# A gated cross-attention and mixture-of-experts kernel: order of low halves in the second pass, a norm, a turn and heads on VectorE, and final products beside the last activations

**Profile.** One profiled execution on the slowest core, in us unless ns is written; L12 is line 12 of the kernel. 1 busy time (PEld: TensorE's weight loads), 2 busy tenths in 40 slices (PEclk: granted clock), 3 DMA queues, 4 the chain that ended last, 5 costly groups with the idle time before them and its releaser, 6 DMA issues.

```text
span 854.2 us, 23830 instructions
## 1 busy us (share of the span) xinstructions
PE 798.2 (93%) x9954; PEld 382.5 (45%) x9954; DVE 540.5 (63%) x965; ACT 671.7 (79%) x840; POOL 509.3 (60%) x391
## 2 busy tenths in 40 slices
PE   7977998786989998999799999999999999999996
PEld 2654666454655555433233343433434334433433
DVE  3999866547668787566366466565665664764443
ACT  3433554525667866789999999999999999999993
POOL 1263622405753453248478778778787787787774
PEclk9997999898999999999899999999999999999998
DMA  8890299981022221656555555555555555555551
GB/s 288 170 233 25 72 166 201 199 159 28 29 59 69 84 62 44 161 144 157 127 148 155 162 152 154 165 158 148 163 155 161 157 153 151 163 162 161 141 158 38
DMA packets 85026, 117.09 MB, mean 137 GB/s; under 512 B 13075, under 2 KB 65427, under 8 KB 84692
## 3 DMA queue, kind: packets, MB, share of 16 engines
q1 hardware_dynamic: 84920, 115.58, 51.8%
HBM read 101.32 MB, written 6.94 MB: 127 GB/s over the span
## 4 chain that ended last, share of the span: by engine, by line
PE 71%; ACT 12%; DVE 9%; POOL 3%; issue 3%; DMA 0%; POOLq 0%; ACTq 0%; SPq 0%; DVEq 0%
PE PB L734 22%; PE PA L722 16%; ACT WK L1378 8%; PE PT L722 7%; PE PB L543 7%; PE PA L526 5%; PE PB L744 2%; PE PT L619 2%; PE PB L583 2%; POOL WK L1411 2%; PE PA L487 2%; POOL SM L1405 1%; DVE SM L804 1%; DVE DC L914 1%; PE PB L472 1%
## 5 line engine op out<-in xcount | busy, mean ns | idle before, releaser
L1469 POOL TENSOR_TENSOR WK<-WK 128x512 f32<-128x512 f32 x240 | 321.9, 1341 | 114.2 <-DVE WK L1176 104.1
L1378 ACT ACTIVATE WK<-PA 128x1024 f32<-128x1024 f32 x349 | 360.8, 1145 | 9.1 <-PE PA L722 8.4
L734 PE MATMUL PB<-WK,EW 128*32 128x512 f32 x2048 | 265.4, 594 | 0.5 <-ACT WK L1378 0.5
L722 PE MATMUL PA<-RA,EW 98*32 98x512 f16 x2792 | 201.6, 381 | 1.4 <-ACT WK L1378 1.4
L1378 ACT ACTIVATE WK<-PT 128x1024 f32<-128x1024 f32 x163 | 187.9, 1153 | 1.1 <-PE PT L722 0.8
L722 PEld LDWEIGHTS PA<-RA,EW 98*32 98x32 f16 x2792 | 66.9, 95 | 156.9 <-issue 75.9
L1411 POOL TENSOR_TENSOR WK<-WK 128x512 f16<-128x512 f32 x64 | 91.6, 1446 | 74.6 <-ACT WK L1249 73.6
L1405 POOL TENSOR_TENSOR SM<-SM 128x4 f32<-128x4 f32 (+1 forms) x24 | 32.1, 1337 | 138.2 <-DVE SM L843 71.3
L722 PE MATMUL PT<-RA,EW 98*32 98x512 f16 x1304 | 99.3, 381 | 5.0 <-ACT WK L1378 5.0
L1246 ACT ACTIVATE WK<-PA,CV 128x512 f16<-128x512 f32 x64 | 44.0, 688 | 53.9 <-PE PA L526 52.9
L734 PEld LDWEIGHTS PB<-WK,EW 128*32 128x32 f32 x2048 | 61.7, 111 | 54.4 <-DVE WK L1176 1.4
(11 more groups left out here) (176 smaller groups left out, 1109.6 us busy)
## 6 DMA issues: line engine op xcount, KB each, us to landing
RA<-wpd SPq DMA_DIRECT2D x128, 134.1 KB, 5.7
W1h<-wtd SPq DMA_DIRECT2D x128, 128.0 KB, 2.7
DC<-wtd SPq DMA_DIRECT2D x128, 128.0 KB, 2.8
W2h<-wtd SPq DMA_DIRECT2D x128, 128.0 KB, 2.7
W2l<-wtd SPq DMA_DIRECT2D x128, 128.0 KB, 2.8
WK<-in_x SPq DMA_DIRECT2D x16, 512.0 KB, 3.8
RA<-DC SPq DMA_DIRECT2D x96, 64.0 KB, 2.0
out<-WK SPq DMA_DIRECT2D x16, 256.0 KB, 2.8
```

Source lines behind the costliest of these rows:

```text
L722: m = pe.matmul(pre(k)[32 * j:32 * j + 32, 512 * q:512 * q + 512], EW1[0:98, 128 * e + 32 * j:128 * e + 32 * j + 32], TS[0:98, h, 512 * b: ...
L734: m = pe.matmul(o[32 * q:32 * q + 32, :], EW2[:, 32 * e:32 * e + 32], hb[:, 512 * q:512 * q + 512], start=True, stop=True)
L1378: ac.activation(HB[n % NH][:, 1024 * p:1024 * p + 1024], pre(k)[:, :], ACT.Gelu, scale=1.0 / SC).then_inc(a_gelu, 1)
L1469: po_.tensor_tensor(AC[g], AC[g], PR[m % 3], ALU.add).then_inc(g_ac, 1)
```

**Starting point.**

- median of 3 runs: 858.41 us (855.7, 858.99, 858.41)
- profiled execution: 855.96 us, its span 854.2 us, mean granted clock 0.972
- busy, share of the span: PE 798.2 us (93%), ACT 671.7 (79%), VectorE 540.5 (63%), POOL 509.3 (60%)
- the chain that ended last: PE 71%, ACT 12%, DVE 9%, POOL 3%, issue 3%
- gelu L1378: 512 of about 1.15 us, one end every 0.9 us
- multiply L1176: 256 of 0.75 us
- addition L1469: 240 of 1.34 us

**Computes.**

```python
# first part: gated long convolution with two feed-forward blocks
z   = norm(ctx @ W_in + b_in) * g_ln + beta_ln
h   = silu(pe @ Wp1 + bp1) @ Wp2 + bp2          # the filter
c   = causal_convolution(exp(-t * exp(a)) * h, z)
xr  = ffn(norm(x); g1, be1, W1a, b1a, W1b, b1b) # norm, silu(y W + b) W' + b', + input
y   = ffn(xr * c;  g2, be2, W2a, b2a, W2b, b2b)
x   = x + tanh(g_xattn) * y
# second part: experts over heads of 32
t   = (norm(x) @ Wm + bm).reshape(-1, 32)       # 32768 heads
w   = softmax(t @ expert_emb)                   # 16 experts, the best two are used
e   = gelu(t @ W1[e] + b1[e]) @ W2[e] + b2[e]   # all 16 experts computed
out = x + tanh(g_ffn) * ((sum of the two w * e) @ Wo + bo)
```

**Patch.** VectorE's order ahead of the second pass changes: the low halves of turned block 0 move ahead of the shift of block 1, and the last `first_out` ahead of gate 2. In the steps of the second pass the low halves of heads go ahead of the shift of the third norm. POOL makes the first low part of the last first-pass block ahead of the power of `norm2(0)`. PE issues `up(0)` and `up(1)` ahead of the third turn of block 6. ACT no longer does the heads of blocks 6 and 7, nor norm and turn of block 7; VectorE does these in the loop (`heads_hi`, `last_norm`, `turn_hi`). The routing of block 1 goes to iterations 10 to 23. The final products of block 7 are parted by group `g`: those of group 0 stand ahead of `down(255)`, in PSUM banks that gelus have left (`FL`). The last addition and low half are VectorE's. The semaphores `v_n3`, `v_hi`, `v_hh`, `v_cl` are new.

```diff
+ROUTE1 = (10, 11, 12, 13, 14, 15, 16, 17, 18, 19, 20, 21, 22, 23)
-HEADS6, NORM7, TURN7, HEADS7 = 1, 4, 5, 8
+HEADS6, NORM7, TURN7, HEADS7 = 1, (2, 3, 4, 5), 6, 9
...
+        FL = [PA[:, 1024:1280], PA[:, 1536:1792], PT[:, 0:256], PT[:, 512:768]]
...
 # PE
-                else:
-                    third_turn(6)
...
+            def last_finish(g):
+                if g == 0:
+                    pe.wait_ge(g_cm, 2 * NB - 1)
+                else:
+                    pe.wait_ge(v_cl, 1)
+                for t in range(4):
+                    if g == 0 and t == 2:
+                        pe.wait_ge(a_gelu, 2 * N - 1)
+                    for i, (a, bb) in enumerate(THREE):
+                        for q in range(4):
+                            r0 = 128 * t + 32 * q
+                            m = pe.matmul(FL[t][32 * q:32 * q + 32, :], combined(NB - 1, g)[bb][:, r0:r0 + 32],
+                                          WO[a][:, 256 * g:256 * g + 256], start=(g + i == 0), stop=(g == 1 and i == 2))
+                    if g == 1:
+                        m.then_inc(p_fin, 1)
             up(0)
             up(1)
+            third_turn(6)
             weights_turned(0, take_pt("wt", 0, 0))
...
                     down(n - 1)
+                if n == N - 1:
+                    last_finish(0)
...
-            for t in range(4):
-                finish(NB - 1, t)
+            last_finish(1)
 # VectorE
+            def turn_hi(t):
+                for k in range(2):
+                    ve.wait_ge(p_turn, 2 * t + k + 1)
+                    if k == 0:
+                        ve.wait_ge(*xt_freed(t - 2))
+                    ve.tensor_copy(XT[t % 2]["h"][:, 512 * k:512 * k + 512], pt("turn", t, k)).then_inc(v_hi, 1)
...
+            def heads_hi(b):
+                ht = heads_of(b)
+                for g in range(2):
+                    ve.wait_ge(p_head, 2 * b + g + 1)
+                    ve.tensor_scalar(ht["h"][:, 512 * g:512 * g + 512], pt("head", b, g), 1.0 / SC, None,
+                                     ALU.mult).then_inc(v_hh, 1)
+            def last_norm(t):
+                sm, mv, rs = place(norm3(7))
+                if t == 0:
+                    ve.wait_ge(g_pow, norm3(7) + 1)
+                c0 = 1024 * 7 + 256 * t
+                a = ve.tensor_scalar(WSP[:, c0:c0 + 256], XR[:, c0:c0 + 256], mv[:, 2 * t:2 * t + 1], rs[:, t:t + 1],
+                                     ALU.subtract, ALU.mult)
+                if t == 3:
+                    a.then_inc(v_n3, 1)
...
             gated_stats(1)
+            turn_lo(turn2(0))
             norm_shift(norm2(1))
+            first_out(7)
             gate(2)
-            turn_lo(turn2(0))
-            first_out(7)
...
                 second_sum(s)
+                if s >= 2:
+                    heads_lo(s - 2)
                 if s >= 1:
                     norm_shift(norm3(s - 1))
-                if s >= 2:
-                    heads_lo(s - 2)
...
-                if e == 15:
+                if n == N - 1:
+                    ve.wait_ge(v_mul, N)
+                    ve.wait_ge(*summed(n - 1))
+                    ve.tensor_tensor(AC[g], AC[g], dst, ALU.add).then_inc(v_mul, 1)
+                    ve.wait_ge(v_mul, N + 1)
+                    ve.tensor_copy(combined(b, g)["h"], AC[g]).then_inc(v_cm, 1)
+                    ve.wait_ge(v_cm, 2 * NB)
+                    ve.tensor_tensor(combined(b, g)["l"], AC[g], combined(b, g)["h"], ALU.subtract).then_inc(v_cl, 1)
+                elif e == 15:
...
-            norm_shift(norm3(7))
-            heads_lo(6)
             for n in range(N + 1):
+                if n == HEADS6 + 1:
+                    heads_hi(6)
+                    heads_lo(6)
+                if n in NORM7:
+                    last_norm(NORM7.index(n))
                 if n == TURN7 + 1:
+                    turn_hi(turn3(7))
                     turn_lo(turn3(7))
                 if n == HEADS7 + 1:
+                    heads_hi(7)
                     heads_lo(7)
...
+                when = ROUTE if n >= 32 else ROUTE1
 # ACT
-                if n == HEADS6:
-                    heads(6)
-                if n == NORM7:
-                    third_norm(7)
-                if n == TURN7:
-                    turn(turn3(7))
-                if n == HEADS7:
-                    heads(7)
 # POOL
             for s in range(2, NB):
-                power(s + 1)
-                layer1_lo(s)
+                if s + 1 < NB:
+                    power(s + 1)
+                    layer1_lo(s)
+            layer1_lo(7, range(1))
+            power(norm2(0))
+            layer1_lo(7, range(1, 4))
             power(norm2(1))
```

More of the change, by code:

```diff
@@ L111, in output_uses @@
             out.append(("fin", 4 * (n // 32 - 1) + FIN.index(n % 32)))
-    return out + [("fin", 28 + t) for t in range(4)]
+    return out
 def flamingo_kernel(nc, xd, ctxT, peT, wp1, wp2, win, w1a, w1b, w2a, w2b, wm, wo,
@@ L257, in flamingo_kernel @@
         a_hi, a_silu, a_co, a_hh, a_n2, a_n3 = (sem("a_" + n) for n in ("hi", "silu", "co", "hh", "n2", "n3"))
+        v_n3, v_hi, v_hh, v_cl = (sem("v_" + n) for n in ("n3", "hi", "hh", "cl"))
         a_exp, a_gelu = (sem("a_" + n) for n in ("exp", "gelu"))
@@ L288, in xt_freed, with heads_high @@
                     return p_head, 2 * b + 2
+        def heads_high(b, g):
+            return (a_hh, 2 * b + g + 1) if b < 6 else (v_hh, 2 * (b - 6) + g + 1)
         def gated(b):
@@ L389, in spread_heads @@
                                  ht["l"][32 * q:32 * q + 32, :].rearrange("p (g n) -> p g n", g=2)).then_inc(s_tl[b], 16)
-                sp.wait_ge(a_hh, 2 * b + 2)
+                sp.wait_ge(*heads_high(b, 1))
                 for q in range(4):
@@ L603, in third_turn @@
             def third_turn(b):
-                pe.wait_ge(a_n3, b + 1)
+                pe.wait_ge(*((a_n3, b + 1) if b < 7 else (v_n3, 1)))
                 turn(turn3(b), WSP[:, 1024 * b:1024 * b + 1024])
@@ L624, in logits @@
                 ht = heads_of(b)
-                pe.wait_ge(a_hh, 2 * b + 2)
+                pe.wait_ge(*heads_high(b, 1))
                 pe.wait_ge(v_hl, 2 * b + 2)
@@ L787, in turn_lo @@
                     hi, lo = (XT[t % 2][h][:, 512 * k:512 * k + 512] for h in "hl")
-                    ve.wait_ge(a_hi, 2 * t + k + 1)
+                    if t < 23:
+                        ve.wait_ge(a_hi, 2 * t + k + 1)
+                    else:
+                        ve.wait_ge(v_hi, k + 1)
                     ve.tensor_tensor(lo, pt("turn", t, k), hi, ALU.subtract).then_inc(v_lo, 1)
@@ L878, in heads_lo @@
                 for g in range(2):
-                    ve.wait_ge(a_hh, 2 * b + g + 1)
+                    ve.wait_ge(*heads_high(b, g))
                     ve.scalar_tensor_tensor(out=ht["l"][:, 512 * g:512 * g + 512], in0=pt("head", b, g), scalar=1.0 / SC,
@@ L1195, in finish @@
                 ve.scalar_tensor_tensor(
-                    out=OB[u][:, 256 * (t % 2):256 * (t % 2) + 256], in0=po("fin", 4 * b + t)[:, 0:256], scalar=GFS,
+                    out=OB[u][:, 256 * (t % 2):256 * (t % 2) + 256], in0=po("fin", 4 * b + t)[:, 0:256] if b + 1 < NB else FL[t], scalar=GFS,
                     in1=XR[:, 1024 * b + 256 * t:1024 * b + 256 * t + 256], op0=ALU.mult, op1=ALU.add).then_inc(v_fin, 1)
@@ L1215, in vector_program @@
                     down(n - 1)
-                if n // 32 + 1 < NB and n % 32 in ROUTE:
-                    route(n // 32 + 1, ROUTE.index(n % 32))
+                when = ROUTE if n >= 32 else ROUTE1
+                if n // 32 + 1 < NB and n % 32 in when:
+                    route(n // 32 + 1, when.index(n % 32))
                 if n >= 32 and n % 32 in FIN:
@@ L1459, in pool_program @@
                         po_.wait_ge(g_bo, 1)
-                        po_.wait_ge(a_n3, 8)
+                        po_.wait_ge(a_n3, 7)
                     add_row(XR[:, 1024 * b + 256 * t:1024 * b + 256 * t + 256]).then_inc(g_xo, 1)
@@ L1464, in pool_program @@
                     b, g, e = iteration(m)
+                    if m == N - 1:
+                        break
                     if e:
```

**Outcome.** The kernel now needs 1.1% less time.

The changed kernel takes 848.36 us in the median of four executions (845.51 to 852.99) against 857.06 of before (854.79 to 858.99, four): ratio 0.9886, 95% interval 0.9848 to 0.9924. Timed once more, six against eleven, it is 847.9 against 856.41: 0.9877 (0.9838 to 0.9916). Faster by 1.2%, 8 to 9 us. The forecast was 842; its range, 837 to 849.5, holds both medians, which lie 6 us above the forecast itself. The profiled executions differ by 10.5 us in span (854.2 to 843.7) where the sum said 15.2. A second pair of them differs by 15.4 us (861.8 to 846.4), so one pair doesn't measure the change to better than some us.

A forecast was written before the change was run, and what follows sets the result against it. PE and ACT were taken as full in the expert loop, with PE holes between the passes. Terms 8.6 + 3.3 - 0.4 + 0.1 + 1.6 + 2.0 = 15.2 us took 855.96 to 840.8; run levels made it 842, range 837 to 849.5.

The forecast's parts named there:

- rival (d): Between the passes: halves in the early order aren't early because ACT's high ones come later; -9 us, 849; chance 0.10.
- rival (a): Behind the passes, the chain through ACT's norm takes over and half of 8.6 us is given back; -11, 846; chance 0.14.
- the wait of 1.1 us ahead of the 25th expert product: Sign in the expert loop: PE waits 1.2 us for VectorE's low heads there.
- the first turn after the heads of block 0: Sign in the second pass: this turn comes within 1 us of those heads.
- Between the passes: Ahead of the second pass: layer 1 starts 6.6 us earlier, 2.0 more from a busy PE; 8.6 us gained, bounds 5 to 9.
- 1.9 us of room: Second pass: low halves ready at 212.3, PE reaches the next layer 1 at 214.2, so the chain has 1.9 us spare.
- Heads first: Second pass, first heads: low halves ahead of the third norm's shift gain 2.2 + 0.5 + 0.6 = 3.3 us; bounds 1.7 and 3.5.
- Later steps: Second pass: the shift ahead of the logits' maxima costs 0.1 us in each of four steps, -0.4 us.
- End of the pass: Block 6's later third norm leaves PE idle 2.2 us, two expert products slip into the hole; net 0.1 us gained.
- ACT's work on VectorE: Start of the expert loop: 2.8 us less PE idle, 1.2 lost waiting for heads; 1.6 us gained, bounds -1 and 3.5.
- The end: Last products: 1.9 us lost, 2.7 gained behind, 1.2 gained by VectorE's addition and subtraction; sum 2.0 us, bounds 0.5 and 3.
- Rival (c): Expert loop: POOL additions lock out VectorE's 14 routing instructions, norms and heads wait; slower by 3 us, 861; chance 0.05.

The follow-up runs named there:

- Experiment 2: The changed kernel with the shift of the third norm ahead of the low halves of heads again, in all steps; span 846.0 us.
- experiment 1: The changed kernel with VectorE's and POOL's order between the passes as before; span 850.2 us, 14.7 us from the last first-pass block to the second pass.
- Experiment 5: The changed kernel with the first two expert product groups behind the turn of block 6's third norm again; stretch 3 95.0 us, stretch from last layer 2 to `up(2)` 5.88.
- Experiments 3: The changed kernel with heads of blocks 6 and 7, block 7's norm and turn back on ACT, block 1's routing at old iterations; span 846.6 us.
- 7: The changed kernel with VectorE's halves of block 7's turn and heads one multiply earlier; 58.80 us from `up(2)` to the exponentials against 60.7.
- experiment 4: The changed kernel with the end as before: final products, POOL's last addition and low half; 12.8 us from last activation to end, span 853.3 us.
- 6: The changed kernel with the first half of the last final products behind the last expert product; 9.4 us from the last activation to the end.

**Why the prediction was right or wrong.**

The places were right and the direction too: each hole that the forecast named changed. The time is right by its range alone. The medians lie 6 us above the 842: three of the six terms gave less than forecast, by 1.8, 2.6 and 1.5 us, the end gave 0.9 to 1.4 more, and the forecast started from 858.4 where the medians of before are 857.1 and 856.4. In part luck brought the time inside, since the upper end, 849.5, was set for rival (d), which didn't come. What came is a part of rival (a), 1.8 us given back instead of half of 8.6, and two losses that no rival had: at the end of the pass and in the work moved to VectorE. Of the signs named, PE's first layer 1 of the second pass (no wait, 5.18 us) and the wait of 1.1 us ahead of the 25th expert product came; the first turn after the heads of block 0 came 1.5 us behind them and not within 1 us.

- **Between the passes, 8.6 us forecast: right up to the turn behind layer 1, 6.8 two blocks later.** Layer 1 starts 6.7 us earlier after stretch 0 is taken off, and the turn behind it 8.6 (216.03 - 191.52 against 208.46 - 192.57). Rival (a) then took part of it. The norm of block 2 on ACT started at 216.68, 1.5 us behind PE's layer 1 of block 9. The instruction ahead of its power (L850) took 0.94 us beside POOL's gate, against 0.27 at 200.34. The low parts behind the norm were late, with a power operation of 1.00 us between them, and PE waited 0.41 us in layer 2. Layer 2 of block 9 and the heads lost 1.7 us of the 8.6 and the next term together: from layer 1 of block 9 to the end of block 2's layer 2 the gain is 1.6 us where 3.3 was forecast. The loss belongs to this term and not to the next. Experiment 2 has the new order and the old place of the shift; from the last first-pass block to layer 2 of the fourth block it takes 69.3 us, and before 76.1. In experiment 1 the slower layer 1 cost nothing by the third block. The step that failed is "1.9 us of room": it was counted to PE's next layer 1, not to the chain of the third norm and the heads, where ACT's backlog arrives.
- **Heads first, 3.3 us: right as an edit** (some 2 and 1.2 in experiment 2).
- **Later steps, -0.4: -0.2.**
- **End of the pass, +0.1: wrong, -2.5.** The later norm was right (1.91 us idle, the turn 0.9 us later). But "the products slip into the hole, and PE has 0.98 us less to do" left out what these products did where they stood: they covered the low halves of the turn, for which the turned weights wait (0.97 us). And the clock fell, which I had priced at 1.2 us and left out of the sum; it took 1.4 in this profile and 1.2 to 2.7 in the eight with two holes. Experiment 5 shows both.
- **ACT's work on VectorE, +1.6: wrong in size, +0.1.** PE's idle time from `up(2)` on fell as far as ACT goes and the 1.1 us wait came as forecast (1.2). But there was less to gain: PE's idle time in the rows of before sums to 2.6 us from `up(2)` to the exponentials, where I reckoned 3.3 up to the 25th expert product. And beside the wait of 1.1 about 1.0 us was left, not 0.5: the two-buffer waits stayed (0.30 and 0.21), and PE waited 0.40 us for multiply 6, which stands behind the turn's four halves in VectorE's queue and whose bank the logits and the next expert product need. I had checked that queue against the heads only. Experiments 3 and 7 show that the part as a whole is worth 0.1 us, and that it would be worth 1.9 more without VectorE's two waits.
- **The end, +2.0: 3.4, 2.9 in the second pair, mis-sized** (2.0 to 3.3 by experiment 4). Both counts, of products and of VectorE's instructions, were right. But products at 0.056 us were priced as if this were their speed; in fact they ran at a lower clock, after a PE wait of 3.99 us. With the clock up the early half cost 1.3 us on PE and delayed the last expert product by 0.6 (0.75 us behind the last activation, against 0.15), not 1.9, and the late half takes 1.5. Where the clock falls again, as in four of eight profiles, the late half takes 2.6 to 2.75. Experiments 4 and 6 show it.
- Sum by stretches of the first two profiles: -1.1 (stretch 0), +8.6, +1.6, -0.2, -2.5, +0.1, +0.6 (loop), +3.4 = 10.5 us. The loop's 0.6 is spread, since the second pair shows 430.7 and 430.6. The rest of the distance to the median is the spread of executions.
- Rival (c) had no part: 14 routing steps in a row took 0.34 to 1.23 us each, and the loop ran at its old pace.

**What to carry to other kernels.**

Before an instruction moves out of a place, ask what it hides there: two products that fill one hole open another. Price PE's work at the clock that it will have behind the change, not at the one in the trace; where a hole stays ahead of it, give both prices, since the same hole of 2.80 us went either way here. Take small holes close together as seriously as one large one. Where work goes to another engine's queue, check each instruction behind it, and try it one place earlier: the position was worth more than the move. And when single gains are put together, look again for what arrives late now: here a transfer that landed late took back half of one.

**What the runs showed of the hardware.**

- The granted clock fell behind two holes of 1.91 and 0.97 us (48 products in 6.29 us; in the seven profiles in which this part is as in the changed kernel, stretch 4 is 7.1 to 8.6 us), also behind 0.97 and 0.98 (7.3), but not behind one of 2.89 us (5.35 for the products, 5.9 for the stretch) or, in two profiles, one of 1.95 (5.9). At 246.75 in the earlier trace rows one of 2.38 was followed by a slower layer (granted clock 0.57 from 247 to 251 us). The length of a hole alone doesn't tell it.
- The same hole can go either way: behind the wait of 2.80 us at the end the clock was 1.00 in four profiles and 0.50 to 0.54 in four, behind that of 1.51 ahead of the first heads' turn 0.72 in one (experiment 4) and 1.00 in eight.
- The same VectorE gate beside two POOL gates took 3.44 us in two executions and 1.21 in one: POOL's second instruction doesn't always keep the port. The Trainium skill (page SBUF — State Buffer, section SBUF: two separate sides) gives the pair to whoever starts first, for the whole instruction; both cases agree with it.
- Float32 additions of 128x512 out of SBUF took 0.70 us on VectorE (836.04 in the changed kernel) and 1.26 on POOL.
